# Weighted sums in aligned groups: GpSimd's multiplication moved to VectorE, half of the pick moved to ScalarE

**Trace summary.** How to read it: one execution, slowest core, us unless ns; L and a number is a source line. 1 busy time by engine, 2 the same in 40 slices (tenths; PEclk the granted TensorE clock), 3 DMA queues, 4 the chain that set the end, 5 groups by cost and what they waited for, 6 DMA issues and landing times. The chain is left out here.

```text
span 9425.0 us, 234319 instructions
## 1 busy us (share of the span) xinstructions
PE 7485.0 (79%) x63593; PEld 6723.2 (71%) x63594; DVE 6313.6 (67%) x10418; ACT 3108.7 (33%) x9848; POOL 6542.5 (69%) x6176
## 2 busy tenths in 40 slices
PE   6989999999979999999950377698888888810776
PEld 4669999999978888888850366597777777710665
DVE  9989999999955555555549799543333333308999
ACT  0127777777743333333313100222222222202000
POOL 1127777777777777777743799677777777771776
PEclk8889999999989999999975799999999999955999
DMA  6843333333348888888880577222222222290777
GB/s 185 251 139 102 102 103 104 105 105 104 105 127 220 220 220 219 220 219 220 219 194 26 171 201 202 54 56 58 58 58 58 58 58 58 58 57 20 191 186 181
DMA packets 1997810, 1247.20 MB, mean 132 GB/s; under 512 B 916310, under 2 KB 1805483, under 8 KB 1996688
## 3 DMA queue, kind: packets, MB, share of 16 engines
q1 hardware_dynamic: 1184258, 528.87, 23.0%
q0 software_dynamic: 218688, 558.73, 19.4%
q10 hardware_dynamic: 594766, 158.39, 7.6%
HBM read 741.67 MB, written 507.05 MB: 132 GB/s over the span
## 5 line engine op out<-in xcount | busy, mean ns | idle before, releaser
L1623 POOL DMA_INDIRECT by_dst<-sb x1660 | 1680.9, 1013 | 545.2 <-issue 505.4
L707 POOL DMA_INDIRECT by_src<-sb x1612 | 1606.6, 997 | 553.6 <-issue 467.5
L925 POOL DMA_INDIRECT sb<-kv_table,sb x1660 | 1569.8, 946 | 522.3 <-issue 460.5
L1649 PE MATMUL ps<-sb 128*128 x13280 | 1601.3, 279 | 364.2 <-ACT sb L1671 363.6
L1649 PEld LDWEIGHTS ps<-sb 128*128 128x128 f32 x13280 | 1526.2, 190 | 453.4 <-issue 453.4
L1360 PE MATMUL ps<-sb 128*128 128x128 f32 x7216 | 1028.9, 286 | 572.2 <-DVE sb L1338 270.2
L1360 PEld LDWEIGHTS ps<-sb 128*128 128x128 f32 x7216 | 879.1, 192 | 721.9 <-POOL sb L1323 334.1
L1323 POOL TENSOR_TENSOR sb<-sb 128x512 f32<-128x512 f32 x902 | 1189.9, 1341 | 205.8 <-DMA sb<-by_dst 166.2
L802 PE MATMUL ps<-sb 128*128 128x49 f32 (+1 forms) x6448 | 1264.7, 311 | 0.0
L1338 DVE SCALAR_TENSOR_TENSOR sb<-sb 128x512 f32<-128x512 f32 x902 | 1218.6, 1351 | 0.1
L986 DVE TENSOR_TENSOR sb<-sb,ps 128x1024 f32<-128x1024 f32 x415 | 506.9, 1222 | 998.0 <-DMA sb<-kv_table,sb 979.5
(11 more groups left out here) (235 smaller groups left out, 14048.2 us busy)
## 6 DMA issues: line engine op xcount, KB each, us to landing
sb<-values SPq DMA_DIRECT2D x451, 256.0 KB, 3.1
sb<-by_dst SPq DMA_DIRECT2D x451, 256.0 KB, 3.4
by_src<-sb POOLq DMA_DIRECT2D x83, 1360.0 KB
sb<-by_src SPq DMA_DIRECT2D x415, 272.0 KB
values<-sb ACTq DMA_DIRECT2D x415, 256.0 KB
sb<-in_edge_attr SPq DMA_DIRECT2D x381, 256.0 KB
sb<-kv_table,sb POOLq DMA_INDIRECT x1660
by_dst<-sb POOLq DMA_INDIRECT x1660
```

The lines of the kernel that those rows point to most:

```text
L707: pool.indirect_dma_start(by_src[:, :], bass.IndirectOffsetOnAxis(ap=index[:, slot, j:j + 1], axis=0), rows[:, slot, j, :], None, bounds_c ...
L925: pool.indirect_dma_start(kv[:, slot, j, :], None, kv_table[:, :], bass.IndirectOffsetOnAxis(ap=target[:, slot, j:j + 1], axis=0)).then_in ...
L1623: pool.indirect_dma_start(by_dst[:, :], bass.IndirectOffsetOnAxis(ap=index[:, slot, j:j + 1], axis=0), rows[:, slot, j, :], None, bounds_c ...
L1649: last = nc.tensor.matmul(ps_feat[slot % 2][:, j, 0:FEAT], pick[:, slot % 2, t, j * P:(j + 1) * P], features[:, bass.ds(w[j], 1), t, :].re ...
```

**Timings so far.**

| | us |
|---|---|
| median of 3 runs | 9437.68 (9428.78 to 9481.34) |
| the profiled execution, own time | 9426.63 |
| its span in the profile | 9425.0 |
| busy: PE / VectorE / ScalarE / GpSimd | 7485.0 / 6313.6 / 3108.7 / 6542.5 |
| multiplications of the sums, GpSimd, 902 | 1189.9 |
| picks, VectorE, 902 | 1218.6 |
| matmuls of the sums, PE, 7216 | 1028.9 |

**Computes.**

```python
# layer 0: 8 heads, segments are the source nodes
scores = jnp.einsum('ehd,ehd->eh', qg, kg) @ Wexp
seg_max = jax.ops.segment_max(scores, src, num_segments=n)
exps = jnp.exp(scores - seg_max[src])
a = exps / jax.ops.segment_sum(exps, src, num_segments=n)[src]
v_e = ((x @ Wv)[dst] + edges @ Wev).reshape(-1, HE, HD)
agg = jax.ops.segment_sum(a[:, :, None] * v_e, src, num_segments=n)
self_m = (src == dst).astype(x.dtype)
self_c = jax.ops.segment_sum(v_e * self_m[:, None, None], src, num_segments=n)
out = (self_c - agg).reshape(n, HE * HD) @ Wout + bout
...
# layer 1: 4 heads, 4 relations, segments are (relation, dst)
w = alpha_exp / denom[seg]
msg = (src_feat * w[..., None]).reshape(E, H * D)
out = jax.ops.segment_sum(msg, dst, num_segments=N)
...
x = x + layer0(relu(layernorm(x)))
x = x + layer1(relu(layernorm(x)))
```

**Change tried.** A sum is now one of the 415 aligned groups, plus one extra sum for a window (the group in which a window begins inside a group), in 52 turns of eight main sums and one extra: 468 sums in a stage, 9 slots deep. Extra sums of windows that begin on a group get a first node of 1e6, with which nothing matches. In each sum VectorE makes the pick of two tiles and ScalarE that of the other two, by Relu(1 - |node - key|); VectorE does the multiplication; the weights of two main sums come in one DMA from SyncE instead of one per sum from ScalarE. The subtraction from the own part is done by GpSimd on 4 x 8 columns in each sum of the first stage. In the softmax it is left out. The computation of the lists is changed accordingly, and the stages of the fused loop stand further apart, with FAR raised from 10 to 12. Of the diff the lists and some names are cut.

```diff
@@ -92,8 +92,13 @@
     assert N <= SPARE_NODE
     IN_GROUPS = COLS // TILES
     FULL = TAIL // TILES
+    NO_NODE = 1e6
     GROUPS = -(-((P * COLS + WINDOWS * (P - 1)) // P) // TILES)
-    SUMS = (P * COLS + WINDOWS * (GROUP - 1)) // GROUP
+    MAINS = 8
+    SUM_SLOTS = MAINS + 1
+    SUM_TURNS = -(-GROUPS // MAINS)
+    SUMS = SUM_TURNS * SUM_SLOTS
+    assert SUM_TURNS >= WINDOWS and SUM_SLOTS % BANKS == 0 and (GROUPS - 1) % 2 == 0
     NPOS = GROUPS * GROUP
     TILES_MAX = NPOS // P
     SPARE_TILES = WINDOWS + TILES
...
@@ -1110,6 +1103,8 @@
                                  allow_slow_non_contiguous=True).then_inc(seams_loaded, 16)
                     sp.dma_start(seg_behind[0:P - 1, :], in_runs[1:P, 0, seg:seg + 1],
                                  allow_slow_non_contiguous=True).then_inc(seams_loaded, 16)
+                    if with_self:
+                        sp.wait_ge(self_ready, 1)
                     sp.wait_ge(weights_ready, heads)
                     sp.dma_start(flat, data[:, :, :].rearrange("p t c -> p (t c)")).then_inc(stored, 16)
                     sp.wait_ge(stored, 16)
@@ -1123,22 +1118,10 @@
                         pool.wait_ge(peak_ready, h + 1)
                         pool.tensor_tensor(data[:, :, h], data[:, :, h], whole_seg[h % 2][:, :],
                                            ALU.subtract).then_inc(shifted, 1)
-                    if self_minus:
-                        pool.wait_ge(self_ready, 1)
-
-                    def subtract_from_self(h):
-                        pool.wait_ge(divided, h + 1)
-                        pool.tensor_tensor(data[:, :, h], data[:, :, HE + SELF], data[:, :, h],
-                                           ALU.subtract).then_inc(weights_ready, 1)
-
                     for h in range(heads):
                         pool.wait_ge(log_ready, h + 1)
                         pool.tensor_tensor(data[:, :, h], data[:, :, h], whole_seg[h % 2][:, :],
                                            ALU.subtract).then_inc(normed, 1)
-                        if self_minus and h >= 1:
-                            subtract_from_self(h - 1)
-                    if self_minus:
-                        subtract_from_self(heads - 1)
 
                 @block.tensor
                 def _(pe):
@@ -1176,7 +1159,7 @@
                                              ACT.Ln).then_inc(log_ready, 1)
                         act.wait_ge(normed, h + 1)
                         nc.scalar.activation(data[:, :, h], data[:, :, h],
-                                             ACT.Exp).then_inc(divided if self_minus else weights_ready, 1)
+                                             ACT.Exp).then_inc(weights_ready, 1)
 
                 @block.vector
                 def _(dve):
@@ -1272,59 +1255,104 @@
                                              onward[:, h:h + 1], ALU.mult, ALU.max).then_inc(total_ready, 1)
                         dve.wait_ge(total_ready, h + 1)
 
-    def weighted_sums(total, value_rows, weight_rows, width, heads, key, n):
-
-        PICKS = 4
-
-        def start_of(engine, i):
-            tile = engine.value_load(sum_start[n][:, bass.ds(i, 1)], min_val=0, max_val=TILES_MAX)
-            return tile * P
+    def weighted_sums(total, value_rows, weight_rows, width, heads, key, window, n, self_column=None):
+
+        PICKS = BANKS
+        BY_ACT = TILES // 2
 
         with ExitStack() as st:
-            value = sb(st, [P, WIDE, TILES, D])
-            weight = sb(st, [P, WIDE, TILES * width])
+            value = sb(st, [P, SUM_SLOTS, TILES, D])
+            weight = sb(st, [P, SUM_SLOTS, TILES * width])
             pick = sb(st, [P, PICKS, TILES, P])
+            minus_key = sb(st, [P, BANKS, BY_ACT])
+            distance = sb(st, [P, BANKS, BY_ACT, P])
             ps_sum = [ps(st, [P, 512]) for _ in range(BANKS)]
-            loaded = [sem(f"loaded{s}") for s in range(WIDE)]
-            weights_loaded = [sem(f"weights_loaded{s}") for s in range(WIDE)]
+            loaded = [sem(f"loaded{s}") for s in range(SUM_SLOTS)]
+            weights_loaded = [sem(f"weights_loaded{s}") for s in range(MAINS // 2 + 1)]
+            signed = sem("signed")
             weighted = sem("weighted")
             pick_ready = sem("pick_ready")
+            key_ready = sem("key_ready")
+            distance_ready = sem("distance_ready")
+            act_pick_ready = sem("act_pick_ready")
             summed = sem("summed")
             added = sem("added")
             cleared = sem("cleared")
+
+            value_groups = value_rows[0:NPOS, :].rearrange("(g p j) c -> g p j c", p=P, j=TILES)
+            weight_groups = weight_rows[0:NPOS, :].rearrange("(g p j) c -> g p (j c)", p=P, j=TILES)
+
+            def columns(slot):
+                return weight[:, slot, :].rearrange("p (j c) -> p j c", j=TILES)
+
+            def first_node(slot, turn):
+                if slot == MAINS:
+                    return extra_first[n][:, bass.ds(turn, 1)]
+                return main_first[n][:, bass.ds(turn * MAINS + slot, 1)]
+
             with nc.Block() as block:
 
                 @block.sync
                 def _(sp):
                     def load(i, slot, turn):
-                        first = start_of(sp, i)
-                        wait(sp, summed, i - WIDE + 1)
-                        sp.dma_start(value[:, slot, :, :], value_rows[bass.ds(first, GROUP), :].rearrange(
-                            "(p j) c -> p j c", j=TILES)).then_inc(loaded[slot], 16)
-
-                    pipelined(sp, SUMS, [load], WIDE)
+                        if slot == MAINS:
+                            first = sp.value_load(extra_start[n][:, bass.ds(turn, 1)], min_val=0,
+                                                  max_val=(GROUPS - 1) * TILES) * P
+                            wait(sp, summed, i - SUM_SLOTS + 1)
+                            sp.dma_start(weight[:, slot, :], weight_rows[bass.ds(first, GROUP), :].rearrange(
+                                "(p j) c -> p (j c)", j=TILES)).then_inc(weights_loaded[slot // 2], 16)
+                            sp.dma_start(value[:, slot, :, :], value_rows[bass.ds(first, GROUP), :].rearrange(
+                                "(p j) c -> p j c", j=TILES)).then_inc(loaded[slot], 16)
+                            return
+                        g = turn * MAINS + slot
+                        last = isinstance(turn, int) and turn == SUM_TURNS - 1
+                        if slot % 2 == 0:
+                            wait(sp, summed, i - SUM_SLOTS + 2)
+                            pair = weight_groups[g:g + 1, :, :].to_broadcast([2, P, TILES * width]) if last and g == GROUPS - 1                                 else weight_groups[bass.ds(g, 2), :, :]
+                            sp.dma_start(weight[:, slot:slot + 2, :],
+                                         pair.rearrange("a p c -> p a c")).then_inc(weights_loaded[slot // 2], 16)
+                        wait(sp, summed, i - SUM_SLOTS + 1)
+                        sp.dma_start(value[:, slot, :, :], value_groups[bass.ds(min(g, GROUPS - 1) if last else g, 1), :, :, :]
+                                     .rearrange("a p j c -> (a p) j c")).then_inc(loaded[slot], 16)
+
+                    pipelined(sp, SUMS, [load], SUM_SLOTS)
 
                 @block.scalar
                 def _(act):
-                    def load_weights(i, slot, turn):
-                        first = start_of(act, i)
-                        wait(act, summed, i - WIDE + 1)
-                        act.dma_start(weight[:, slot, :], weight_rows[bass.ds(first, GROUP), :].rearrange(
-                            "(p j) c -> p (j c)", j=TILES)).then_inc(weights_loaded[slot], 16)
-
-                    pipelined(act, SUMS, [load_weights], WIDE)
+                    a = nc.scalar
+
+                    def key_of_pick(i, slot, turn):
+                        act.wait_ge(weights_loaded[slot // 2], 16 * (turn + 1))
+                        wait(act, distance_ready, i - BANKS + 1)
+                        a.activation(minus_key[:, slot % BANKS, :], columns(slot)[:, 0:BY_ACT, key], ACT.Identity,
+                                     bias=first_node(slot, turn), scale=-1.0).then_inc(key_ready, 1)
+
+                    def measure(i, slot, turn):
+                        act.wait_ge(key_ready, i + 1)
+                        wait(act, act_pick_ready, i - BANKS + 1)
+                        for j in range(BY_ACT):
+                            last = a.activation(distance[:, slot % BANKS, j, :], count1[:, :], ACT.Abs,
+                                                bias=minus_key[:, slot % BANKS, j:j + 1])
+                        last.then_inc(distance_ready, 1)
+
+                    def choose(i, slot, turn):
+                        act.wait_ge(distance_ready, i + 1)
+                        wait(act, summed, i - PICKS + 1)
+                        a.activation(pick[:, slot % PICKS, 0:BY_ACT, :], distance[:, slot % BANKS, :, :], ACT.Relu,
```

(138 more changed lines are left out.)

**Outcome.** Faster: a run takes 2.2% less time than it did.

With the change the kernel takes 9238.05 us (median; 9234.49 to 9239.15) against 9435.76 us before; the ratio is 0.9776, 95% interval 0.9755 to 0.9798, a gain of about 198 us.

What follows compares the result with a forecast made beforehand. VectorE was taken to bound both stages of sums; about 130 us gained there and about 25 in the first softmax, about 160 us in sum, gave 9275 us, range 9185 to 9395.

Steps and rivals of the forecast that it cites:

- VectorE sets the pace of the sums: Both stages of weighted sums: VectorE, busy 200.00 of 200 us, sets the pace at 1.46 us per sum.
- A sum goes from 1.46 to 1.28 us: Both stages of sums: 468 sums each at 1.28 us, 1200 us instead of about 1330, gaining about 130 us.
- The pick is long because of GpSimd beside it: Sums: the pick costs 2.6 ns a column against 1.14 in the softmax, through interference from GpSimd's multiplication.
- The rival, a pick that is slow by its own operands: Sums: broadcast operands slow the pick, VectorE still needs 1.47 us, kernel about 9465 us; chance of slower 0.07.
- The durations: VectorE per sum: half pick about 0.3 us, multiplication 0.6, addition 0.2, in all 1.1 to 1.2 us with gaps.
- three engines near each other: Sums: VectorE at 1.1 to 1.2 us, PE 1.13 and DMA about 1.1 lie close, so 1.28 us is expected.
- That operation, said to be small: First stage of sums: the 32 columns GpSimd subtracts per sum were called small, with no figure given.
- The first softmax without GpSimd's subtractions: First softmax: GpSimd's eight subtractions of 6871 ns go, which gains about 25 us.
- The fused loop, forecast at a few us either way: Fused loop: its time changes by a few us at most, in either direction.

**Why the prediction was right, and which of its steps were not.**

**The main cause of the gain.** Half of the pick moved from VectorE to ScalarE; the multiplication taken off GpSimd did not pay. The two moves, each with and without the other:

| | whole pick on VectorE | half of it on ScalarE |
|---|---|---|
| multiplication on GpSimd | 9430.75 us (kernel before, in its runs beside the others; sums not aligned) | 9219.20 us (subtraction in the softmax) |
| multiplication on VectorE | 9430.57 us | 9238.05 us (the change); 9250.53 us (subtraction in the softmax) |

With the change whole except that VectorE makes all of the pick, the kernel took 9430.57 us, the time of the kernel before; half of the pick on ScalarE is worth 193 us by the medians. With half of the pick on ScalarE and the multiplication left on GpSimd it took 9219.20 us, 31 us less than the same kernel with the multiplication on VectorE. The upper left kernel has 902 sums that are not aligned and an older fused loop, the others 936; what alignment alone does was not tried.

**VectorE sets the pace of the sums: right for the kernel after, half of it for the kernel before.** With the change, 256 ns more of pick on VectorE (741 instead of 485) made a sum of the first stage 0.20 us longer. Before the change GpSimd was busy without a gap there too, 450.9 of 450 us; its multiplications took 1501 ns in the mean, the shortest of all 1042 (the figures behind the count are minimum, median and maximum):

```profile
L1323 POOL TENSOR_TENSOR sb<-sb x902: 1042/1498/1602, 5298.1 to 9402.2; 128x512 f32<-128x512 f32 x181
```

So the two engines, each held up by the other, set the 1.46 us there together; VectorE's own work was a pick of 741 ns and an addition of 275. In the second stage GpSimd had gaps (154.35 of 200 us busy) and VectorE alone was full.

**A sum goes from 1.46 to 1.28 us: right, with luck in it.** 234 sums in 300 us of the first stage are 1.28 us; the second stage has 1.24, from 1.49. The two stages with their stores became 144 us shorter; 130 were forecast. But the figure was reached by durations that were too small and an addition for a wrong reason, which made up for each other (below).

**The pick is long because of GpSimd beside it: right about the pick, wrong as a source of gain.** The forecast compared 2.6 ns a column with 1.14 in the softmax and read the difference as interference. A whole pick without GpSimd's multiplication took 741 ns instead of 1344, and a spare GpSimd multiplication, for which nothing waited, made the half pick 1058 ns instead of 484 and the kernel about 250 us longer. The Trainium skill, page "SBUF — State Buffer", section "Who interferes with whom", says that a VectorE operation with two inputs in SBUF and a GpSimd operation that reads SBUF contend for one pair of ports, and that the one issued second blocks. The traces agree: the half pick, issued while GpSimd was at work, became longer by 574 ns; the multiplication, issued before it, stayed at 678; the addition, with one input in PSUM, stayed at 275. In the timeline of that run the block is not of the whole operation: the half pick ended 0.28 us after GpSimd's operation, though alone it takes 0.48. But GpSimd did its multiplication for a delay of 603 ns on the whole pick or 594 on the half (1077 instead of 483), and VectorE needs about 690 for it. The exchange is a small loss; the trace of the kernel before alone could have told it, since its shortest pick took 739 ns and VectorE's multiplication of 512 columns in the fused loop 685 (first all picks of that kernel, then the row of the loop, 5905 to 6080 us):

```profile
L1338 DVE SCALAR_TENSOR_TENSOR sb<-sb x902: 739/1343/1625, 5300.8 to 9402.9; 128x512 f32<-128x512 f32 x181
```

```profile
L1570 DVE TENSOR_TENSOR sb<-sb 128x512 f32<-128x512 f32 x2 | 1.3, 685 | 0.0
```

**The rival, a pick that is slow by its own operands: it fell.** On the same operands a whole pick took 741 ns, not 1344, once GpSimd's multiplication was gone from beside it.

**The durations: too small.** The forecast took 0.3 us for the half pick, 0.6 for the multiplication, 0.2 for the addition, 1.1 to 1.2 us in all, scaling by columns. Measured were 485, 689 and 285 ns, whose overlap leaves 1.28 us. The pick took 741 ns for 512 columns and 485 for 256: 1.0 ns a column and about 229 ns that don't shrink with the size; the operation on 1660 columns in the softmax, 1887 ns, lies on the same line. So the softmax's 1.14 ns a column was no price for a short operation. Half of a pick costs two thirds of it. The Trainium skill, page "VectorE: DVE Perf Modes", section "The TRN2 errata — SBUF-src ops pay a fixed extra latency per instruction", gives (N+151)/0.96 ns for an fp32 addition of two tensors, 691 for 512 columns; the multiplications here took 678 to 699.

**The 1.28 us put down to three engines near each other: wrong reason.** The forecast added 0.1 us because TensorE and the DMA engines would be close to their limits. VectorE alone is busy for 99% of the first stage, and GpSimd's subtraction on 32 columns is the cause of the 0.04 us between the stages: without it the first stage also has 1.24 us. That operation, said to be small, costs 20 us of the first stage; leaving the subtraction out of the softmax gives back 29.5 there.

**The first softmax without GpSimd's subtractions, forecast at 25 us: about right.** It stores 35 us earlier, of which 4 were gained before it begins (its load is issued at 4865.59 instead of 4869.87 us). VectorE's backward scan there went from 6715 to 3676 ns once GpSimd's subtractions were gone from beside it; with them put back alone it took 6732.

**The fused loop, forecast at a few us either way: too small.** It went from 173.05 to 158.38 us, at a lower mean granted clock (0.76 against 0.92, means of stretches at 0.50 and 1.00, which are 1.2 and 2.4 GHz), so the clock is not why. In a stretch of 20 us in the middle of the loop PE is now busy for 20.00 us, where it was for 12.71, and in its last 29 us only GpSimd's indirect DMAs still go out; before, PE worked to the end. So waits on PE's way went; which of the new distances between the stages did it was not tried. These 15 us, 14 more than forecast in the sums and 10 more up to the end of the softmax, less about 4 lost in the other stretches, are most of the 37 us by which the time came out below the forecast.

**What to carry to other kernels.**

When an engine is "busy" all the time, ask how long its operations take alone: the shortest one in the trace, or the same one in a stage where the neighbour rests. Here the wait for the neighbour lay inside the duration (1344 ns against 741), and taking the neighbour away wins only that wait, to be set against the price of doing its work elsewhere (603 ns against about 690). What paid here was to give work to an engine that was idle in the sums and whose operations took the same with and without GpSimd's multiplication in the kernel (387 and 386 ns on 128 columns), and even then a halved operation cost more than half (485 ns of 741).

**What the runs showed that I had not expected.**

- An engine can show 200 of 200 us busy with a little over half of the work: with the multiplication on GpSimd the half pick's 1077 ns held 483 ns of work, and that kernel was still the fastest of all, at 9219.20 us, with VectorE and GpSimd both full and ScalarE at 197.52 of 200 us.
- Moving a 512-column multiplication from GpSimd to VectorE, with the pick left whole, changed the kernel by nothing that can be measured (9430.57 against 9430.75 us, the groups, the softmax and the fused loop changed as well): the two stages of sums with their stores became 36.8 and 13.3 us longer, which ate the gains of the softmax and the loop.
